# Register loads of VectorE behind the source one-hot instead of in front of it

### What is the reference?

```python
# first graph: 41250 edges, 1250 nodes; edge counts become the matrix C
out = jax.ops.segment_sum(norm[:, None] * h[src], dst, num_segments=N)
# two banks of 8 experts, one expert for each token
h = gelu(einsum('ecd,edf->ecf', buf, W1) + b1[:, None, :])
out = einsum('ecf,efd->ecd', h, W2) + b2[:, None, :]
# second graph: edge weights become the matrix A
exp_e = exp(weighting_gate - m)
out0 = segment_sum(atten_e[:, None] * Mfeat[dst], src, ...)
```

### What was edited?

The load of the positions moves from in front of `make`, whose first instruction is the source one-hot, to behind that instruction. The expert's number of the next tile is loaded at the same place, into a register of its own, instead of at the head of each bias sum. All three users of `sums` (the first matrix, the shared expert's stage, the expert tiles) have the new order.

```diff
-            def make(self, dve, b, p, between=lambda i: None):
+            def make(self, dve, b, p, between=lambda i: None, load=lambda: None):
...
                 one_hot(dve, src, pairs(srow, q, PAIR)).then_inc(self.rows, 1)
+                load()
...
-            def sums(self, dve, b, n, p, last=False):
+            def sums(self, dve, b, n, p, last=False, load_too=lambda: None):
...
+                base = []
                 for k in range(n):
-                    if PAIR * k % LOADS == 0:
-                        base = self.bases(dve, PAIR * b + PAIR * k, min(LOADS, PAIR * (n - k)))
+
+                    def load():
+                        if PAIR * k % LOADS == 0:
+                            base[:] = self.bases(dve, PAIR * b + PAIR * k, min(LOADS, PAIR * (n - k)))
+                        if k == 0:
+                            load_too()
...
                     if last and k == n - 1:
+                        load()
                         for i in range(PAIR):
                             add(i)
                     else:
-                        self.make(dve, b + (k + 1), (p + k + 1) % 2, add)
+                        self.make(dve, b + (k + 1), (p + k + 1) % 2, add, load)
...
+                    expert_reg = dve.alloc_register("expert_of_bias")
...
+                        def load_expert(j):
+                            dve.reg_load([expert_reg], tile_expert[0:1, ds(b * ST + j, 1)])
+
                         def bias(j):
-                            e = dve.value_load(tile_expert[0:1, ds(b * ST + j, 1)], min_val=0, max_val=NE - 1)
+                            e = dve.snap(expert_reg, min_val=0, max_val=NE - 1)
...
+                        load_expert(0)
                         bias(0)
+                        load_expert(1)
...
                             bias(j)
-                            graph.sums(dve, batch, n, p, last)
+                            graph.sums(dve, batch, n, p, last, lambda: load_expert(j + 1))
```

### Where does the old version spend its time?

One profiled execution on the slowest core, in us unless ns is written; L12 is line 12 of the kernel. 1 busy time (PEld: TensorE's weight loads), 2 busy tenths in 40 slices (PEclk: granted clock), 3 DMA queues, 4 the chain that ended last, 5 costly groups with the idle time before them and its releaser, 6 DMA issues. The chain is left out here.

```text
span 863.0 us, 13246 instructions
## 1 busy us (share of the span) xinstructions
PE 745.0 (86%) x4069; PEld 541.6 (63%) x4070; DVE 509.9 (59%) x1207; ACT 227.0 (26%) x456; POOL 85.2 (10%) x109
## 2 busy tenths in 40 slices
PE   4998995899999986989899994999994998986886
PEld 2655553685867865656667773776762787864564
DVE  4487887666210566487677772577762773467432
ACT  3511112413122111500132221222223673011331
POOL 7000000000000001454011020000005310000000
PEclk9999996899999987999999998899997899999899
DMA  9900000000030000936377253222226211100011
GB/s 313 407 32 1 1 1 2 1 1 0 4 117 0 1 1 4 356 119 231 105 227 222 88 136 118 64 86 86 73 72 208 81 44 36 63 0 0 25 49 46
DMA packets 40203, 73.80 MB, mean 86 GB/s; under 512 B 3711, under 2 KB 13763, under 8 KB 40026
## 3 DMA queue, kind: packets, MB, share of 16 engines
q1 hardware_dynamic: 35010, 57.18, 19.3%
q0 software_dynamic: 4736, 15.49, 5.8%
q10 hardware_dynamic: 408, 0.50, 0.2%
HBM read 47.65 MB, written 25.51 MB: 85 GB/s over the span
## 5 line engine op out<-in xcount | busy, mean ns | idle before, releaser
L308 PE MATMUL PS<-hot_key_a,hot_w_a 128*128 128x160 bf16 x972 | 88.0, 233 | 11.5 <-DVE hot_w_a L202 8.1
L308 PEld LDWEIGHTS PS<-hot_key_a,hot_w_a 128*128 128x128 bf16 x972 | 72.6, 98 | 36.9 <-issue 28.9
L202 DVE TENSOR_TENSOR hot_w_a<-hot_src_a,part 128x768 bf16<-128x768 bf16 x162 | 85.5, 553 | 7.4 <-DVE hot_key_a L195 5.3
L409 PE MATMUL PS<-XT,w_gate 128*128 128x256 f32 x320 | 83.6, 388 | 1.8 <-ACT G L416 1.8
L427 PE MATMUL PS<-w_gnn,XT 128*128 128x512 f32 x160 | 78.5, 620 | 2.0 <-DMA w_gnn<-in_gnn_w 2.0
L1521 PE MATMUL PS<-W,xgT 128*128 x272 | 69.0, 399 | 1.5 <-ACT xgT L1610 1.5
L1536 PE MATMUL PS<-W,hT 128*128 x136 | 65.4, 603 | 1.4 <-ACT hT L1619 1.4
L409 PEld LDWEIGHTS PS<-XT,w_gate 128*128 128x128 f32 x320 | 55.5, 190 | 8.3 <-ACT G L416 2.2
L308 PEld LDWEIGHTS PS<-hot_key_c,hot_src_c 128*128 128x128 bf16 x324 | 26.5, 102 | 48.3 <-DVE hot_key_c L195 28.5
L1521 PEld LDWEIGHTS PS<-W,xgT 128*128 128x128 f32 x272 | 51.2, 199 | 8.2 <-issue 2.2
L308 PE MATMUL PS<-hot_key_c,hot_src_c 128*128 128x160 bf16 x324 | 41.5, 245 | 13.2 <-DVE hot_key_c L195 12.7
(11 more groups left out here) (271 smaller groups left out, 1313.2 us busy)
## 6 DMA issues: line engine op xcount, KB each, us to landing
routed<-zeros SPq DMA_DIRECT2D x2, 4352.0 KB, 25.5
xg<-routed SPq DMA_DIRECT2D x34, 256.0 KB, 2.6
expert_out<-yo SPq DMA_DIRECT2D x34, 256.0 KB, 2.1
W<-in_W_sp SPq DMA_DIRECT2D x16, 512.0 KB, 8.1
X<-in_x SPq DMA_DIRECT2D x8, 512.0 KB, 5.9
W<-in_W_fq SPq DMA_DIRECT2D x8, 512.0 KB, 4.7
W<-in_W_fq POOLq DMA_DIRECT2D x8, 512.0 KB, 5.7
w_gnn<-in_gnn_w SPq DMA_DIRECT2D x2, 1024.0 KB, 13.3
```

The lines of the kernel that those rows point to most:

```text
L202: return dve.tensor_tensor(to.rearrange("p r (m t) -> p r m t", t=2), hot.rearrange("p r (m t) -> p r m t", t=2), pairs(part[:, m, :, :, : ...
L308: mm = pe.matmul(self.bank(i, p)[:, 0:KW], rows[:, r, :], self.hot_key[:, p, r, :], start=(j == 0 and (s == 0 or not self.weighted)), stop ...
L409: m = pe.matmul(PS[4 + g % 2][:, 0:CH], w_gate[l][:, k, g * P:(g + 1) * P], XT[:, k, ds(c * CH, CH)], start=(k == 0), stop=(k == KD - 1))
```

### How long did it take before?

| what | us |
|---|---|
| median of 3 runs | 864.1 (862.9 to 866.3) |
| the profiled execution's own time | 864.78 |
| its span | 863.0 |
| PE busy | 745.0 (86%) |
| DVE busy | 509.9 (59%) |
| ACT busy | 227.0 (26%) |

### What happened to the run time?

The edit saved 1.1% of the run time.

The kernel takes 854.45 us (852.53 to 856.55) in place of 863.66 us (862.9 to 866.3, the three runs above and one more): a ratio of 0.9889, 95% interval 0.9857 to 0.9920. It is faster by 9.2 us. The profiled execution took 854.56 us.

The account below looks back on a forecast made before the run. TensorE was taken to set the pace in the expert tiles, VectorE alone at the end of the first matrix's stage. 864.1 - 3 (first matrix) - 2 (tiles) = 859.1, rounded to 859 us; range 852 to 866 us.

Parts of the forecast that it names:

- How much is hidden: Expert tiles: about half of the load gaps hidden behind the source one-hot, 0.5 to 1.0 us exposed ahead of the destination one-hot.
- TensorE's share in the tiles: Expert tiles: TensorE can win back at most 4.9 + 3.2 = 8.1 us of waits for weighted one-hots; 2 us taken.
- TensorE as the pace-setter of the tiles: Expert tiles: TensorE sets the pace, waiting for VectorE's weighted one-hots only 4.9 us in one stretch, 3.2 us in the other.
- The first matrix: First graph's one-hot sums: 27 x 0.33 = 8.9 us of VectorE gaps go, giving 3 us of TensorE's 12.7 us wait.
- The way in which it could have become slower: 34 tiles: two full-length loads in sequence delay one-hots some 0.15 us each, 5 us more, 869 us; chance of slower 0.11.

### Why the forecast held, and which of its terms was mis-sized

The forecast was 859 us with a range of 852 to 866 us; 854.45 us lies within it, and the direction was right. But it counted 5 us of gain where 9.2 us came, and the split was wrong: the expert tiles were put at 2 us, and with the new order in the tiles alone 6.4 us came. The range was wide enough to hold this.

**The main cause** is VectorE's gaps in the expert tiles. VectorE read registers in front of the bias sum that begins a tile (mostly 0.47 us) and of the source one-hot that follows it (mostly 0.46 to 0.61 us, 1.08 us in every second tile with two batches) while no work of its own was running. Behind the issue of a one-hot of 0.56 us part of this is hidden, VectorE's turn in a tile becomes shorter, and TensorE hardly waits any more for the weighted one-hots, which VectorE makes next: 1.6 us in place of 8.1 us over both banks. The granted clock in the two stretches of tiles is 1.00 before and after, so the clock has no part in it. With the new order in the tiles alone the kernel took 857.75 us against 864.14 us before (ratio 0.9909, 0.9882 to 0.9936); with it in the first matrix alone 864.48 us (0.9990, 0.9973 to 1.0008).

**How much is hidden came out about right in total.** The forecast had about half of the gaps hidden and 0.5 to 1.0 us exposed in front of the destination one-hot, the one that follows the loads now. Over the 30 tiles of both banks the gaps of loads fall from 30.9 us (17.4 at the source one-hot, 13.5 at the bias sum) to 17.1 us, that is by 45%. Tile by tile the gap at the destination one-hot spreads wider than forecast: 0.42 to 0.77 us with three registers and 0.54 to 1.17 us with five in the loops over the tiles, and from nothing to 0.81 us in the tiles that the program writes out one by one. The Trainium skill says in Perfetto Trace Analysis, Sequencer Loop, that the sequencer pushes engine instructions into a queue, where they wait, and executes control instructions itself. The trace agrees: a load behind an issued one-hot runs beside it, and with the expert's number alone moved there 1.3 us of gaps was left in front of all destination one-hots of these tiles, where the bias sums had 13.5 us before.

**The term that failed is TensorE's share in the tiles**: "at most 8.1 us; I take 2 us". Here 8.1 us is TensorE's whole wait for weighted one-hots. It won back 6.5 us of it, and the stretches of tiles became 7.3 us shorter (100.1 to 95.5 and 96.0 to 93.3). The step from "half of the gaps is hidden" to "a quarter of the wait goes" had no ground. Half of the gaps is 13.8 us over 30 tiles, 0.46 us a tile. TensorE's wait was 8.1 / 30 = 0.27 us a tile, so half was enough to end nearly all of it. With only the positions moved the kernel took 858.81 us, with only the expert's number 858.18 us, against 857.75 us with both: each part alone already cut TensorE's wait to 2.7 and 2.1 us, so little was left for the other.

**TensorE as the pace-setter of the tiles** was said too strongly. It was busy for 94% of the first bank's tiles, but VectorE's idle time there was nearly all its own: 16.9 us of register loads against 1.5 us of waiting for the expert's first product at the bias sum. Two engines so evenly matched share the pace, and the small wait of the one measures how far the other is behind.

**The first matrix** was put at 3 us. The forecast took 27 gaps of 0.33 us, 8.9 us, from VectorE there. That the waits for TensorE listed in front of its source one-hots also come to 8.9 us is chance: they are 16 stops of up to 1.7 us. VectorE's idle time in the stage fell by only 3.8 us, since its wait at the sums into the matrix grew from 7.5 to 11.1 us. The stage itself gave these 3.8 us, and 3.5 us when changed alone, where the whole showed no gain (864.48 us). In that kernel's trace, of one of its longer runs, TensorE's entry into the first bank took 2.9 us more; four of its ten runs took 860.84 to 862.68 us, and no trace shows one of these. On top of the changed tiles it may be worth up to some 3 us (857.75 us without it, 854.45 and 853.77 us with it, from different sets of runs, with intervals that overlap). How much of it reaches the end stays open.

**The way in which it could have become slower**, a destination one-hot that comes later because two loads now stand in front of it, is there in part. The forecast's price for it was 0.15 us in each of 34 tiles. Before, from the start of the bias sum to that of the destination one-hot of a tile with two batches (timeline of VectorE, kernel before):

```profile
599.40 0.42 DVE L1591 TENSOR_TENSOR h<-PS,b 128x256 f32<-128x256 f32 x1 [0.48 <-issue]
...
601.37 0.65 DVE L195 TENSOR_TENSOR hot_key_a<-iota,key 128x960 bf16<-128x960 bf16 x1
```

This is 1.97 us; after the change it is 591.22 - 589.16 = 2.06 us in the same tile. The 0.09 us that are lost are outweighed by the 0.48 us gap in front of the bias sum, which is gone. In the tile behind it, with one batch, the destination one-hot comes earlier: 1.51 us before, 1.30 us after.

### What carries over to other kernels?

A register load can run beside an instruction that its engine has just been given: put the loads behind one, and read from the trace what stays exposed. Here, behind one-hots of 0.56 us, one register left next to nothing (1.3 us in front of 45 destination one-hots), and in the loops over the tiles one register with four more left 0.54 to 1.17 us. When two engines hand work to each other, set the time freed per round against the wait of the other engine per round: if it is larger (here 0.46 us against 0.27 us a tile), most of the wait goes, and further savings give little more. A gap that a profile puts down to another engine, at an instruction whose wait has long been met, is to be looked for in the instructions that the profile does not count.

### What did the runs show of the hardware that was not expected?

The gap that a load leaves did not follow the number of registers alone. In the kernel before, four registers left 0.45 to 0.47 us or 1.07 to 1.10 us in front of the source one-hot, by turns, in the loops over the tiles. Two registers mostly left 0.51 to 0.61 us there, and 0.17 to 0.27 us in the tiles that the program writes out. What makes the difference stays open.

The granted clock at the entry of the first bank went with the wait in front of it. Where TensorE waited 0.85 to 1.11 us for the first routed tile, it kept 1.00 (2.4 GHz) and the first product took 1.99 us. Where it waited 1.71 to 2.10 us, in the three profiled executions with the shorter first matrix and no added work, the first product took 3.78 us, about twice as long, and the stretch's mean clock was 0.75 or 0.76. Eight added transposes (1.04 us) shortened the wait from 1.95 to 0.85 us and brought the 1.99 us back, but not the whole's time: at the next turn of the banks, after 7.7 to 7.9 us of waiting, TensorE ran slow for one product more (3.78 and 3.42 us, where the changed kernel had 3.71 and 1.92 us). That the gain at one place and the loss at the other are one effect was not shown. With only the positions moved in the tiles TensorE kept 1.00 at the entry, and yet at the turn only one product was slow (3.78 and 1.92 us). Nor was it shown why the first routed tile arrived later behind a shorter first matrix (2.71 us from its issue to TensorE's first transpose before, 3.71 us after).
